# Turning four more groups by DMA and issuing loads two groups ahead in an attention and mixture-of-experts kernel

## The edit

`FIRST_BY_DMA` goes from 12 to 8: groups 8 to 11 take the DMA path, so POOL gets the step `rlo1` in slots 9 to 12, and in those slots `x1t` of TensorE and `lo1` of VectorE do nothing (the first returns at once, the second likewise, for groups turned by DMA). The other constant, `LOAD_AHEAD` = 12, leaves the loads up to slot 11 where they were; slot 12 issues loads 12, 13 and 14, and each later slot n issues load n+2.

```diff
+LOAD_AHEAD = 12
-FIRST_BY_DMA = 12
+FIRST_BY_DMA = 8
...
     "r9": dict(
-        pool=("prepare xn1"),
+        pool=("prepare xn1 rlo1"),
     "r10": dict(
-        pool=("xn1 qn prepare"),
+        pool=("xn1 qn rlo1 prepare"),
     "r11": dict(
-        pool=("xn1 prepare qn"),
+        pool=("xn1 prepare qn rlo1"),
     "r12": dict(
-        pool=("prepare qn xn1"),
+        pool=("prepare qn xn1 rlo1"),
...
             for n in range(4, SLOTS):
-                if n < M:
-                    load(n)
+                for m in (n,) if n < LOAD_AHEAD else (n, n + 1, n + 2) if n == LOAD_AHEAD else (n + 2,):
+                    if m < M:
+                        load(m)
                 m = n - LAG["rlo1"]
                 if m < M and by_dma(m):
                     sp.wait_ge(S["rlo1"], m - FIRST_BY_DMA + 1)
```

## What the kernel has to compute

```python
def layer(x):                         # x: (32, 64, 64, 128), 4 images to a core
    h = layernorm(x)                  # over channels
    q, k, v = split(h @ w_qkv)        # 4 heads of 32
    q = softmax(q, over=channels of a head) / sqrt(32)
    k = softmax(k, over=all 4096 tokens of the image)
    context = einsum('bnhd,bnhe->bhde', k, v / 4096)
    o = einsum('bhde,bnhd->bnhe', context, q) @ w_out + b_out
    x = x + layernorm(o) * ln_scale
    t = layernorm(x)
    p = softmax(t @ router_w + router_b)          # 8 experts
    top_p, top_i = top_k(p, 2); top_p = top_p / sum(top_p)
    y = t @ expert_w[e] + expert_b[e]             # for each expert e
    return x + sum(top_p * y[top_i])
```

## Baseline

| | |
|---|---|
| time, median of 3 runs | 429.31 us (428.95 to 429.82) |
| profiled execution | 430.09 us, span 428.3 us on its slowest core |
| busy share of the span | TensorE (PE) 91%, VectorE (DVE) 88%, ScalarE (ACT) 79%, GpSimd (POOL) 78% |
| granted TensorE clock, by core | 0.980 to 0.994 |

### One profiled run, no edit

The page is one execution under the profiler, slowest core; times in us unless marked ns, Lnnn a source line. Parts: engine busy times, 40 slices in busy tenths (PEclk is TensorE's granted clock), DMA queues, the critical chain, the costliest instruction groups (busy, mean ns, idle before and its releaser), DMA issues. The chain is left out here.

```text
span 428.3 us, 10796 instructions; the slowest of 8 cores (424.9 to 428.3 us)
## 1 busy us (share of the span) xinstructions
PE 390.5 (91%) x2649; PEld 249.8 (58%) x2649; DVE 376.8 (88%) x1479; ACT 339.1 (79%) x1074; POOL 333.9 (78%) x592
## 2 busy tenths in 40 slices
PE   5998797699999999999999998999999999989881
PEld 4676576566666665656666666666665555544430
DVE  4468799899999999989999998999899999979874
ACT  3366856589888899988988997999987788887972
POOL 6456646856998899998988998997578877777785
PEclk9999999999999999999999999999999999999997
DMA  6422002227568865784787676547324334334602
GB/s 171 87 76 71 30 2 51 51 51 112 113 135 86 136 125 124 121 128 107 130 137 135 136 115 144 91 106 133 83 69 90 80 81 93 89 73 106 142 27 73
DMA packets 37249, 41.86 MB, mean 98 GB/s; under 512 B 22851, under 2 KB 24643, under 8 KB 37188
## 3 DMA queue, kind: packets, MB, share of 16 engines
q1 hardware_dynamic: 32100, 22.76, 25.7%
q0 software_dynamic: 4944, 18.22, 22.9%
q10 hardware_dynamic: 144, 0.20, 0.2%
HBM read 9.31 MB, written 8.39 MB: 41 GB/s over the span
## 5 line engine op out<-in xcount | busy, mean ns | idle before, releaser
L706 ACT ACTIVATE prod<-px,gate 128x128 f32<-128x128 f32 x512 | 148.4, 394 | 14.4 <-PE px L561 13.3
L1127 DVE SCALAR_TENSOR_TENSOR acc<-px,gate,acc 128x128 f32<-128x128 f32 x312 | 106.2, 340 | 2.4
L559 PE MATMUL px<-we_h,x2h 128*128 128x512 f16 x256 | 96.8, 378 | 9.4 <-DVE acc L1127 6.1
L561 PE MATMUL px<-we_h,x2l 128*128 128x512 f16 x256 | 96.9, 379 | 0.0
L560 PE MATMUL px<-we_l,x2h 128*128 128x512 f16 x256 | 96.9, 378 | 0.0
L805 POOL TENSOR_SCALAR xn<-xa,nmean,rs 128x128 f32<-128x128 f32 x128 | 55.4, 444 | 20.4 <-ACT rs L660 20.4
L880 POOL TENSOR_TENSOR prod<-prod 128x640 f32<-128x640 f32 (+1 forms) x31 | 56.2, 1812 | 0.0
L829 POOL TENSOR_SCALAR xn<-x,nmean,rs 128x128 f32<-128x128 f32 x128 | 55.2, 440 | 0.2 <-ACT rs L660 0.2
L513 PE MATMUL pq<-mix,qt 128*128 128x256 f32 x224 | 54.4, 385 | 0.2 <-DVE qe L1020 0.2
L559 PEld LDWEIGHTS px<-we_h,x2h 128*128 128x128 f16 x256 | 24.8, 97 | 48.6 <-issue 38.9
L513 PEld LDWEIGHTS pq<-mix,qt 128*128 128x128 f32 x224 | 40.5, 190 | 7.5 <-issue 1.8
(11 more groups left out here) (172 smaller groups left out, 991.7 us busy)
## 6 DMA issues: line engine op xcount, KB each, us to landing
prod<-prod POOLq DMA_DIRECT2D x23, 640.0 KB, 6.0
xa<-in_x SPq DMA_DIRECT2D x32, 256.0 KB, 3.2
out<-acc SPq DMA_DIRECT2D x31, 256.0 KB, 2.9
prod<-prod POOLq DMA_DIRECT2D x6, 512.0 KB, 5.1
prod<-in_L_ffn_expert_w SPq DMA_DIRECT2D x1, 512.0 KB
x1s<-rows SPq DMA_TRANSPOSE x20, 4.1
out<-acc SPq DMA_DIRECT2D x2, 128.0 KB, 1.9
wq<-in_L_conv_w_qkv ACTq DMA_DIRECT2D x1, 192.0 KB, 3.4
```

Source lines behind the costliest of these rows:

```text
L559: mm(bank, hi, we_h[:, w], start=True, stop=False)
L561: mm(bank, lo, we_h[:, w], start=False, stop=True).then_inc(S["exps" if half else "expv"], 1)
L706: last = af(prod[:, m % PR, e, tile_of(t)], unit_bank(m, 2 * t + 1)[:, e * P:(e + 1) * P], ACT.Copy, scale=gate[:, m % 2, t, HALF + e:HALF ...
L1127: v.scalar_tensor_tensor(out=a, in0=unit_bank(m, 2 * t)[:, e * P:(e + 1) * P], scalar=gate[:, m % 2, t, e:e + 1], in1=x2[:, m % X2, tile_o ...
```

## On the chip

The kernel needs nearly the same time, 0.5% more.

The changed kernel took 432.17 us (median of 8 runs), against 429.43 us for the kernel before. Three of its 8 runs, at 449.8 to 451.4 us, were disturbed and are left out of the comparison; the others, at 430.8 to 432.4 us with a median of 431.85 us, give a ratio of 1.005 (95% interval 1.003 to 1.0071). The change makes the kernel 0.5% slower, about 2 us. The profiled execution took 430.81 us, with a span of 429.0 us on core 5; the span before was 428.3 us on core 1.

A forecast was written before the change was run, and what follows sets the result against it. The prediction took VectorE as busiest in most of the front and TensorE as nearly full between 90 and 290 us. From 429.3 us it subtracted 0.5 for the front and 2 for the loads: 426.8 us, range 424.0 to 430.0.

The forecast's parts named there:

- The front: Slots 9 to 12, about 40 to 63 us: moving groups 8 to 11 to the DMA path gains 0.5 us.
- 1.7 us for load 10: Sync queue: load 10, held behind group 8's turn, lands at 48.3 where VectorE read it at 46.6: 1.7 us new wait.
- 0.8 us for load 11: In the front, after load 10: load 11 costs perhaps 0.8 us.
- Where load 10 leaves: Sync queue: load 10, held behind group 8's turn, leaves at about 45.1 us and lands 3.2 us later.
- The lateness of group 8's own turn: Group 8's DMA turn lands at about 48 us, while its k projection ran at 47.3: 0.7 us late.
- 3.4 us of VectorE's subtractions and their waits: Groups 8 to 11: four VectorE subtractions removed, 2.7 us busy plus 0.7 us of waiting for ScalarE.
- The loads ahead: Slot 12 on, loads leave two slots earlier: 2 us gained of VectorE's 6.4 us of waits between 90 and 290 us.
- The strongest way to the other side: Late turns and loads of groups 8 to 11 stall 3 to 4 us, loads return 1 us: 431.5 us; slower's chance 0.22.

## Review

### Why the prediction was wrong

**The main cause.** The four new DMA turns (transposes of groups 8 to 11) put loads of x behind them in the sync engine's order. On core 5, the slowest in the profile, the turn of group 8 can leave only when normalisation, cast and POOL's subtraction are done, at 44.0 us, and load 10, the load of group 10, stands behind it; VectorE, which takes its steps in a fixed order, stood still for 2.4 us until 48.3 us, and for 2.2 us more until 61.5 us, where load 12 had stood behind the turn of group 10. All eight cores waited for load 10 and five for load 12 too, 3.0 to 4.6 us together between 40 and 90 us, where before it was 0 to 1.0 us. TensorE stood idle behind it, and on seven of eight cores its granted clock fell. The first expert matmul, where the full load begins, came 2.0 us later in the mean (85.6 against 83.6 us) and 3.1 us later on the latest core (87.6 against 84.5 us). What shows it is one change: with the loads two groups ahead already from slot 8, so that a load behind a turn is wanted only two slots later, and the same four DMA turns, the wait for x was gone on all cores, the latest first expert matmul came at 84.4 us, and the kernel took 428.28 us, 0.4% less than the kernel before, where the change took 0.5% more. With the four DMA turns alone and every load in its old slot it took 436.59 us, 1.4% more.

**The front, taken as 0.5 us gained: the step that failed.** The prediction named the mechanism and priced it too low. It counted 1.7 us for load 10, which cost 3.1 us in the mean over the cores (2.4 us on core 5, 4.1 us on core 3); 0.8 us for load 11, for which no core waited; and nothing for load 12, which cost up to 2.2 us and 0.7 us in the mean. Where load 10 leaves was predicted well: at 45.1 us on core 1, that is 15.2 us after load 9, and the cores showed 15.1 us in the mean. What was missed is that VectorE, with the subtraction of group 8 taken out in front of that step, asks for group 10 about 1 us earlier: 15.7 us after load 9 was issued, in the mean, where the kernel before read it 16.6 us after. That part of the work removed only became wait. And load 10 took 3.0 to 4.7 us from its issue until VectorE had it, 3.7 us in the mean, not 3.2 us. For load 12, the prediction stopped following the queue after load 11, but on core 5 the turn of group 10 left only at 55.7 us, and load 12 leaves in the slot behind it, as the first of three; with that load alone in its slot VectorE had it 1.6 us earlier on the same core. The lateness of group 8's own turn, put at 0.7 us, showed as 1.0 us where no load stood in the way. And there was no term for TensorE's clock. The gain set against all this, 3.4 us of VectorE's subtractions and their waits, was less than the waits, 3.7 us in the mean; the 0.5 us of gain was also not the sum of the prediction's own terms, which give 0.9 us without the late turn and 0.2 us with it.

**The clock, a step that is missing from the prediction.** On core 5 of the changed kernel TensorE did almost nothing between 62 and 64 us (0.26 us busy of 2) and little between 68 and 72 us, and then ran at a granted 0.53 and 0.62 until 76 us, that is mostly at the lower of its two levels, 1.2 GHz. Eight matmuls that took 1.97 us at 63.7 us took 3.20 us there. The Trainium skill, page "TensorE: Matmul & The Clock Gate", section "What's actually happening", states that a gate passes half or all of the 2.4 GHz pulses by how busy TensorE has been recently; by that rule, these rows agree. The four cores that fell furthest (0.66 to 0.71 over 5 us, or 0.66 over 10 us) had their first expert matmul at 86.6 to 87.6 us; the four others, waits for x included, at 83.2 to 85.4 us. So the waits, with no fall of the clock or a smaller one (0.83 over 10 us), moved those four to 84.3 us in the mean, 0.7 us over before, and the larger falls go with the other 2.7 us of the cores that set the time. This split is read from one profiled execution; no run changed the clock alone. In the three kernels whose VectorE waited 2 us or more for x between 40 and 90 us, seven of eight cores fell in each profiled execution; in the three where it waited at most 1 us, none, one and two of eight. Giving TensorE its old transposes back as filler, with the waits left in, did not keep the clock up on seven of eight cores and took 433.05 us. A core can also fall without any wait for x: with the loads ahead and the turns as before, one core of eight did. Its TensorE had done the same work as that of another core, at the same places to 0.04 us for some 40 us, and the same eight matmuls then took 3.13 us on it and 1.89 us on the other; their first expert matmuls came at 86.1 and 84.4 us. What decides between two such cores stays open.

**The loads ahead, taken as 2 us gained.** Right. From the first to the last expert matmul the cores took 331.6 us in the mean, 1.7 us less than before, though VectorE's waits for x that went away between 90 and 290 us came to 2.0 to 6.4 us. TensorE had little room: between 90 and 290 us it was busy 98% before (core 1) and 99% after (core 5). With this part alone the kernel took 429.18 us, 0.24% less than before.

**The strongest way to the other side.** The prediction put it at 431.5 us: late turns and loads stall the fixed orders while the first image's context is finished. That is what happened, with the sizes somewhat off. The stall, put at 3 to 4 us, was 2.0 us in the mean and 3.1 us on the latest core, and the loads gave back 1.7 us and not 1 us. The chance of 0.22 for slower was too small, because the price of the late loads, the very thing that decided between the two sides, was worked out for loads 10 and 11 only, and for load 10 with VectorE's old place.

### What to carry to other kernels

When a step moves onto a queue that also issues loads, write down for each load behind it when the step can leave and when the load is wanted, as far as the new waits reach; a load that used to find the queue free can become the longest wait of the stage. Take the place where the load is wanted from the changed kernel: work removed in front of it makes it wanted earlier (here by about 1 us). Move the loads ahead from the first new step on, not from where the next stage begins: that alone turned 0.5% of loss into 0.4% of gain here. And where eight cores run one program, the slowest sets the time, so a stall that lets TensorE's clock fall on some cores costs more than its mean.

### What the runs showed of the hardware

A DMA turn of a 128x1024 f16 tile mostly holds the issuing queue for 1.2 to 1.4 us, and on single cores up to 2.6 us (the turn of group 9 on core 0 of the changed kernel). The load of 256 KB issued right behind the first turn reached VectorE 3.0 us after its issue on core 5, and 3.0 to 4.7 us after it over the eight cores. The first of three loads issued in a row took 4.6 us on core 5; the same load issued alone, at the same place, took 3.0 us.

Two cores that run the same program at the same places can differ in whether the clock falls. With the loads ahead and the turns as before, TensorE's work on cores 1 and 5 matched to 0.04 us from 30 to 69.7 us, and from there the granted clock was 0.50 on core 1 and 1.00 on core 5 between 70 and 72 us.
